# One patch transfer for four channels, planes staged by quarters and written by the queue that reads them, and one flat loop of matmuls

### What does this kernel compute?

```python
def _L0_conv_ref(x, filters, w1, b1):
    xr = x.reshape(Bb * C, 1, Hh, Ww)
    kern = filters.reshape(SO * 2, 1, K, K)              # 24 filters, real and imaginary, 15x15
    feat = conv(xr, kern, padding=7).reshape(Bb, C, SO, 2, Hh, Ww)
    mag = jnp.sqrt(feat[:, :, :, 0] ** 2 + feat[:, :, :, 1] ** 2)
    mag = jnp.swapaxes(mag, -1, -2).reshape(Bb, C * SO, Hh, Ww)
    y = jnp.einsum('oc,bchw->bohw', w1, mag) + b1[None, :, None, None]
    return (y - mean(y)) / jnp.sqrt(var(y) + 1e-05)
x = x + _L0_conv_ref(_gn(x), ...)
x = x + _L1_conv_ref(_gn(x), ...)   # 5x5 convolution, reflect padding
x = x + _L2_conv_ref(_gn(x), ...)   # 3x3 depthwise, kernels made from pooled x
x = x + _L3_conv_ref(_gn(x), ...)   # 16x16 Hartley modes
```

### What does the change do?

Each patch of a body now comes in one PX and one PD transfer instead of four each: the planes in DRAM are laid out by group, copy and channel, so that a partition's four channels are one run. The planes are staged by quarters (16 rows of X, 20 of D) in two halves of HS that take turns. SyncE's queue, not GpSimd's, writes them: 12 writes for a quarter, two (or four) behind the patches of each of the first six bodies of an earlier group, as `STORED` lists. For group 0, eight channels are written first and the other 24 after two bodies. Image 1 is loaded whole, early. On TensorE the loop is flat over pairs, rotated by one period; the order of matmuls in a pair stays. `py` is cleared by VectorE instead of by the first product of a group. The loops of SyncE are unrolled.

```diff
 COPIES = 16
-DQ = QR * ROW
-DCOPY = NQ * DQ + 8
-DRUN = QR * ROW - 4
+DQ = QR * ROW + 16
+DRUN = (SLOTS - 1) * DQ + QR * ROW - 4
 XT = 4 * ROW + 8
-XCOPY = HR // 8 * XT
-XRUN = XT + 4 * ROW - 4
-HALF = HR // 2
-HX = 0
-HD = HALF * ROW
-HSCOLS = HD + (HALF + 4) * ROW + 16
+XQ = 2 * XT
+XRUN = (SLOTS - 1) * XQ + XT + 4 * ROW - 4
+DROWS = QR + 4
+HD = QR * ROW + 16
+STAGE = HD + DROWS * ROW + 24
+HSCOLS = 2 * STAGE
+WRITES = 12
...
+STORED = {0: [1], 1: [2], 2: [3], 3: [4, 5], 4: [6], 5: [7], 6: [8, 9], 7: [10], 8: [11], 9: [12, 13], 10: [14],
+          11: [15]}
...
-        PD = sb("PD", [P, 2, SLOTS, QR * ROW], F16, s0)
-        PX = sb("PX", [P, 2, SLOTS, 2 * XT], F16, s0)
+        PD = sb("PD", [P, 2, SLOTS, DQ], F16, s0)
+        PX = sb("PX", [P, 2, SLOTS, XQ], F16, s0)
...
+        def staging(n):
+            at = n % 2 * STAGE
+            return (HS[:, at:at + QR * ROW].rearrange("p (r h w) -> p r h w", h=2, w=PADW),
+                    HS[:, at + HD:at + HD + DROWS * ROW].rearrange("p (r h w) -> p r h w", h=2, w=PADW))
...
-        planes_d = nc.dram_tensor("planes_d", [P, COPIES, DCOPY], F16)
-        planes_x = nc.dram_tensor("planes_x", [P, COPIES, XCOPY], F16)
-        def diff_to(b, g, r0, r1):
+        planes_d = nc.dram_tensor("planes_d", [NG, COPIES, C * DQ], F16)
+        planes_x = nc.dram_tensor("planes_x", [NG, COPIES, C * XQ], F16)
+        def store_of(n, i, c0=0, c1=C):
+            g = i % 4
             a, e = g // 2, g % 2
...
+            copy = n * COPIES + 4 * (2 * (1 - a) + 1 - e)
+            at = (32 * g + c0) * HSCOLS + n % 2 * STAGE + (1 - a) * ROW + 1 - e
+            if i < 8:
+                t = i // 4
+                return (bass.AP(planes_x, (copy * C + c0) * XQ + t * XT, [[XQ, c1 - c0], [C * XQ, 4], [1, XT]]),
+                        bass.AP(HS, at + 8 * t * ROW, [[HSCOLS, c1 - c0], [ROW, 4], [1, XT]]))
+            return (bass.AP(planes_d, (copy * C + c0) * DQ, [[DQ, c1 - c0], [C * DQ, 4], [1, DQ]]),
+                    bass.AP(HS, at + HD, [[HSCOLS, c1 - c0], [ROW, 4], [1, DQ]]))
+        def stored(n):
+            return 16 * WRITES * (n // 2 + 1)
...
+            sp.dma_start(X[:, NPIX:2 * NPIX], xt[:, NPIX:2 * NPIX]).then_inc(xt_in, 16)
...
+            for i in range(8):
+                dst, src = store_of(0, i, 0, AHEAD_C)
+                sp.dma_start(dst, src).then_inc(first_planes, 16)
+            def patches(n, cq):
+                ab, done = cq % 2, 6 * (n * CQ + cq) + AHEAD - 6
                 sp.wait_ge(m2_done, done)
-                for s in range(SLOTS):
-                    at = c2 * (2 * SLOTS * COPIES * XCOPY) + q * (2 * XT) + (b * C + ab * SLOTS + s) * COPIES * XCOPY
-                    sp.dma_start(PX[:, ab, s, 0:XRUN], bass.AP(planes_x, at, [[XCOPY, COPIES], [1, 8], [1, XRUN]])
-                                 ).then_inc(rows_in[ab], 16)
+                sp.dma_start(PX[:, ab, :, :].rearrange("p s n -> p (s n)")[:, 0:XRUN],
+                             bass.AP(planes_x, (n * COPIES * C + cq * SLOTS) * XQ, [[C * XQ, COPIES], [1, 8], [1, XRUN]])
+                             ).then_inc(rows_in[ab], 16)
                 sp.wait_ge(conv_done, done)
-                for s in range(SLOTS):
-                    at = c2 * (2 * SLOTS * COPIES * DCOPY) + q * DQ + (b * C + ab * SLOTS + s) * COPIES * DCOPY
-                    sp.dma_start(PD[:, ab, s, 0:DRUN], bass.AP(planes_d, at, [[DCOPY, COPIES], [1, 8], [1, DRUN]])
-                                 ).then_inc(diff_in[ab], 16)
-            sp.wait_ge(first_planes, 16 * 12)
-            for b, q0, q1 in [(0, 0, 1), (0, 1, NQ)] + [(b, 0, NQ) for b in range(1, B - 1)] + \
-                    [(B - 1, 0, 1), (B - 1, 1, NQ)]:
-                if (b, q0) != (0, 0):
-                    sp.wait_ge(planes_out, planes_stored(b + 1))
-                if (b, q0) == (B - 1, 0):
-                    sp.wait_ge(lw_split, 1)
-                with sp.Fori(q0, q1) as q:
-                    with sp.Fori(0, PAIRS) as c2:
-                        for ab in range(2):
-                            patches(b, q, c2, ab)
...
+                sp.dma_start(PD[:, ab, :, :].rearrange("p s n -> p (s n)")[:, 0:DRUN],
+                             bass.AP(planes_d, (n * COPIES * C + cq * SLOTS) * DQ, [[C * DQ, COPIES], [1, 8], [1, DRUN]])
+                             ).then_inc(diff_in[ab], 16)
+            def store(n, i):
+                if i == 0:
+                    sp.wait_ge(staged, n)
+                dst, src = store_of(n, i)
+                sp.dma_start(dst, src).then_inc(planes_out[n % 2], 16)
+            sp.wait_ge(first_planes, 16 * WRITES)
+            for n in range(NG):
+                writes = [(q, i) for q in STORED.get(n, []) for i in range(WRITES)]
+                each = len(writes) // 6
+                for cq in range(CQ):
+                    if (n, cq) == (0, 2) or (n and cq == 0):
+                        sp.wait_ge(planes_out[n % 2], stored(n))
+                    patches(n, cq)
+                    if (n, cq) == (0, 1):
+                        for i in range(WRITES):
+                            dst, src = store_of(0, i, AHEAD_C, C)
+                            sp.dma_start(dst, src).then_inc(planes_out[0], 16)
+                    if n == 0:
+                        for later in range(2, B):
+                            part = slice(later * NPIX + cq * CHUNK, later * NPIX + (cq + 1) * CHUNK)
+                            sp.dma_start(X[:, part], xt[:, part]).then_inc(xt_in, 16)
...
+                    for q, i in writes[cq * each:(cq + 1) * each]:
+                        store(q, i)
...
-            def stage(b, x0, x1, d0, d1):
-                base = x0 // HALF * HALF
-                xb = X[:, b * NPIX:(b + 1) * NPIX].rearrange("p (r w) -> p r w", w=WR)
-                rows = slice(x0 - base, x1 - base)
-                link(nc.gpsimd.tensor_copy(hx[:, rows, 0, 4:4 + WR], xb[:, x0:x1, :]))
-                nc.gpsimd.tensor_tensor(hx[:, rows, 1, 4:4 + WR], xb[:, x0:x1, :], hx[:, rows, 0, 4:4 + WR],
-                                        ALU.subtract)
-                at = base - 4
-                r0, r1 = max(d0, 0), min(d1, HR - 4)
-                if d0 < 0:
+            def stage(n):
+                xb = X[:, n // NQ * NPIX:(n // NQ + 1) * NPIX].rearrange("p (r w) -> p r w", w=WR)
+                hx, hd = staging(n)
+                r0 = n % NQ * QR
+                if n >= 2:
+                    gp.wait_ge(planes_out[n % 2], stored(n - 2))
...
+            stage(1)
+            gp.wait_ge(first_planes, 16 * WRITES)
+            stage(2)
+            stage(3)
...
-                for half in range(2):
-                    gp.wait_ge(planes_out, planes_stored(b) + half * 16 * 20)
-                    if half:
-                        stage(b, HALF, HR, HALF - 4, HR)
-                    else:
-                        stage(b, 0, HALF, -4, HALF)
-                    store(b, 4 * half, 4 * half + 4)
+                for n in range(b * NQ, (b + 1) * NQ):
+                    stage(n)
...
+            def opening(I, it, g=None, job=0):
+                high(I, 0)
+                seed(I, 0)
+                if job:
+                    norm_sums(*JOB_AT[job][0:2], JOB_AT[job][0])
+                if g is not None:
+                    ve.wait_ge(y_out, g + 1)
+                    nc.vector.memset(py[:, :, :].rearrange("p h n -> p (h n)"), 0.0)
+                mix_weights(I, it)
+                power(I, 0)
+                low(I, 0)
...
-                    if first:
-                        pe.wait_ge(y_out, g + 1)
-                    if job:
-                        stats(*JOB_AT[job][0:2], to=py[:, 0, :])
-                        pe.wait_ge(sums_taken, JOB_AT[job][0])
...
-                                                    start=first and m == 0 and i == 0, stop=m == 2 and i == 2,
+                                                    start=False, stop=m == 2 and i == 2,
...
-            def pair(g, I, first=False, job=0):
-                for p in range(PERIODS):
-                    period(I, p)
-                    mix(g, I, p // 2, p % 2, first, job)
+            def pair(I):
+                for m in range(PERIODS):
+                    mix(I, m // 2, m % 2)
+                    period(I, m + 1)
             common(-1, 2, 0)
-            for p in range(2, PERIODS):
+            for p in range(2, PERIODS + 1):
                 period(-1, p)
             pe.wait_ge(w1_split, 1)
-            for run, (g0, g1) in enumerate(RUNS):
-                with pe.Fori(g0, g1) as g:
-                    pair(g, g * PAIRS, True, g0 if g0 in JOB_AT else 0)
-                    with pe.Fori(1, PAIRS) as it:
-                        pair(g, g * PAIRS + it)
-            g = NG - 1
-            pair(g, g * PAIRS, True)
-            with pe.Fori(1, PAIRS - 1) as it:
-                pair(g, it + g * PAIRS)
-            period(NI - 1, 0)
-            mix(g, NI - 1, 0, 0)
```

(106 more changed lines are left out.)

53 lines of the change are left out of this document (14 added, 39 removed).

### Where does the old version spend its time?

The page is one execution under the profiler, slowest core; times in us unless marked ns, Lnnn a source line. Parts: engine busy times, 40 slices in busy tenths (PEclk is TensorE's granted clock), DMA queues, the critical chain, the costliest instruction groups (busy, mean ns, idle before and its releaser), DMA issues.

```text
span 2793.6 us, 84869 instructions
## 1 busy us (share of the span) xinstructions
PE 2395.8 (86%) x35147; PEld 1212.1 (43%) x35147; DVE 2019.8 (72%) x2526; ACT 1433.8 (51%) x1620; POOL 402.4 (14%) x288
## 2 busy tenths in 40 slices
PE   2689976665799988989898899979999799998969
PEld 1244532232355544445454454435454355543524
DVE  4658976565587777777776677787777776787874
ACT  2457743343576766667676677657677421120300
POOL 4400056555000000000000000030000031211020
PEclk9899988778899999999999999989999899998989
DMA  8999979888788989889898989969899210001204
GB/s 238 295 250 232 240 219 245 219 223 234 219 242 213 243 209 239 208 212 241 210 239 211 221 233 247 255 167 236 212 241 238 88 76 1 1 1 38 84 30 166
DMA packets 177929, 531.55 MB, mean 190 GB/s; under 512 B 21040, under 2 KB 22224, under 8 KB 172624
## 3 DMA queue, kind: packets, MB, share of 16 engines
q1 hardware_dynamic: 166800, 476.05, 64.3%
q0 software_dynamic: 10368, 50.42, 7.2%
q10 hardware_dynamic: 576, 2.23, 0.4%
HBM read 466.45 MB, written 62.16 MB: 189 GB/s over the span
## 4 chain that ended last, share of the span: by engine, by line
PE 63%; DVE 15%; DMA 10%; issue 6%; SPq 4%; ACT 1%; POOL 1%; DVEq 0%; ACTq 0%
PE pc L1290 27%; PE pp L1290 14%; DMA PD<-planes_d 9%; PE py L1341 8%; PE pc L1394 8%; DVE sR L890 3%; DVE mhl L910 3%; PE pc L1477 3%; PE pc L1512 2%; SPq L423 2%; DVE mhl L904 2%; SPq L418 2%; DVE bst L780 1%; DVE X L1105 1%; PE py L1394 1%
## 5 line engine op out<-in xcount | busy, mean ns | idle before, releaser
L1290 PE MATMUL pc<-PD,fwx 128*32 128x512 f16 x12288 | 801.9, 391 | 143.5 <-DMA PD<-planes_d 95.3
L1290 PEld LDWEIGHTS pc<-PD,fwx 128*32 128x32 f16 x12288 | 367.5, 97 | 482.4 <-issue 114.2
L1290 PE MATMUL pc<-PX,fwx 128*32 128x512 f16 x6144 | 452.9, 391 | 111.7 <-issue 79.3
L890 DVE TENSOR_TENSOR sR<-sR,sI 128x1024 f32<-128x1024 f32 x384 | 504.0, 1313 | 0.7 <-ACT sI L696 0.2
L687 ACT ACTIVATE sR<-pc 128x1024 f32<-128x1024 f32 x256 | 262.8, 1027 | 459.2 <-PE pc L1290 453.2
L910 DVE TENSOR_TENSOR mhl<-sR,mhl 128x1024 f16<-128x1024 f32 x384 | 492.4, 1282 | 0.0
L904 DVE CAST mhl<-sR 128x1024 f16<-128x1024 f32 x384 | 314.8, 820 | 230.2 <-PE py L1341 137.6
L680 ACT ACTIVATE sR<-sR 128x1024 f32<-128x1024 f32 x384 | 403.0, 1049 | 81.3 <-DVE sR L890 81.1
L1290 PE MATMUL pp<-PD,fwx 128*32 128x512 f16 x6144 | 407.5, 392 | 11.0 <-issue 6.5
L1341 PE MATMUL py<-mhl,w1x 128*32 128x512 f16 x4608 | 335.2, 388 | 45.1 <-DVE mhl L910 37.7
L883 DVE COPY pc<-pc 128x512 f32<-128x512 f32 x256 | 178.1, 696 | 180.0 <-PE pc L1290 179.9
(11 more groups left out here) (188 smaller groups left out, 2163.5 us busy)
## 6 DMA issues: line engine op xcount, KB each, us to landing
PD<-planes_d SPq DMA_DIRECT2D x512, 543.0 KB, 9.3
PX<-planes_x SPq DMA_DIRECT2D x512, 273.0 KB, 4.3
planes_d<-HS POOLq DMA_DIRECT2D x16, 1089.2 KB, 17.5
planes_x<-HS POOLq DMA_DIRECT2D x120, 138.0 KB, 11.2
planes_d<-HS POOLq DMA_DIRECT2D x12, 1088.8 KB, 17.7
HS<-basis SPq DMA_DIRECT2D x32, 256.0 KB, 2.6
out<-X SPq DMA_DIRECT2D x32, 256.0 KB, 2.0
X<-xt SPq DMA_DIRECT2D x24, 256.0 KB, 17.9
```

Of the source, the lines that this page charges most:

```text
L890: nc.vector.tensor_tensor(to, to, sI[:, :], ALU.add).then_inc(power_done, 1)
L1290: last = nc.tensor.matmul(to[32 * s:32 * s + 32, :], fwx[:, ab, product, wt, q, ri, :], source(s)[:, :, :, h * PADW:h * PADW + WR], start= ...
```

### What were the times without the change?

| | us |
|---|---|
| time, median of 3 (range) | 2793.92 (2779.73 to 2804.51) |
| profiled execution: own time, span | 2795.4, 2793.6 |
| TensorE matmuls busy, share | 2395.8, 86% |
| VectorE busy, share | 2019.8, 72% |
| ScalarE, GpSimd busy, share | 1433.8, 51%; 402.4, 14% |
| mean granted TensorE clock | 0.943 |
| layer 0 patch products, first to last start | about 43 to 2184 |
| a PD transfer (543 KB), issue to landing, median of 512 | 9.3 |
| a PX transfer (273 KB), issue to landing, median of 512 | 4.3 |
| VectorE `mhl` subtraction (line 910), mean of 384 | 1.282 |
| DMA: read from and written to HBM | 466.45 MB, 62.16 MB |

### Did it help?

The kernel now needs 2.1% more time.

The changed kernel took 2853.85 us (median of four runs, 2845.25 to 2878.0) against 2795.65 us: the ratio is 1.0206, with a 95% interval of 1.0167 to 1.0246. It is slower by 2%. The profiled execution took 2852.41 us, with a span of 2850.6 us.

The account below looks back on a forecast made before the run. Where GpSimd idles, TensorE was taken to bound layer 0 (94% busy), with the DMA engines nearly as full. The sum was 2794 - 90 (writes) - 90 (loop) - 10 (transfers) = 2604, say 2605 us, range 2490 to 2725.

Parts of the forecast that it names:

- spreading the writes: Layer 0, 340 to 1000 us: plane writes spread over twelve groups fill free DMA time; about half of 176 us back, 90 us.
- the flat loop: TensorE's loop in layer 0: removes most of about 95 us of issue waits at group changes; 90 us counted.
- fewer transfers: Patch transfers, startup included: a fourfold smaller number helps the refill a little; 10 us counted.
- 7 to 13% of free time: DMA engines in layer 0: the free part, from shares of 0.93 and 0.87, which the spread writes were to fill.
- 176 lost us: Layer 0, 340 to 1000 us: 8,152 matmuls take 660 us, against 484 us at the steady pace.
- the 14 us of a quarter's writes: Layer 0: a quarter's writes, about 3.3 MB at 233 GB/s, need some 14 us, more than a group has free.
- The rival that the prediction named: Layer 0: writes ahead of patches in one queue fully exposed, 62 MB cost 267 us; about 2885 us; chance of slower 0.07.
- the 36.8 us of waits for issue: TensorE, 800 us of layer 0: five waits, up to 7.6 us each; about 95 us over some 2100 us.

Follow-up runs that it names:

- run 24: Not a label: part of "the two run 24,860 and 25,153 matmuls", where run is a verb; 24,860 belongs to the two transfers of 64 plain rows, 2982.61 us.

### Why was the prediction wrong?

The prediction was 2605 us, from 2794 us before and three gains: 90 us from spreading the writes, 90 us from the flat loop, 10 us from fewer transfers. The measured time was 2854 us, against 2796 us before in the same runs.

**The step that failed is the last and smallest one: that a fourfold smaller number of patch transfers helps the refill a little, 10 us.** It cost 198 us. With one transfer a patch put back to four and all else as changed, the kernel took 2655 us instead of 2854. This is the main cause of the result: with one transfer for four channels, 17.5 KB go into one partition in one run, and the DMA engines, full, move only 218 GB/s of patches (23.98 MB in 110 us at a share of 1.01). At 218 GB/s the 6.73 MB of a pair take 30.9 us, while TensorE's undisturbed pace is 27.4 us (six periods of 4.57 us). The prediction had given the engines 7 to 13% of free time, from their shares of 0.93 and 0.87, and taken their rate as fixed; the same edit lowered the rate and filled them.

**Why it is slow.** Neither the place of the planes in DRAM (2652 us in four transfers with the old order of the copies, 2840 us in one with the copies padded), nor how often a byte is read (2653 us in four transfers and 2848 us in one, with no byte read twice), nor the length of a run by itself (2873 us with short runs that fill one partition after the other) decides. What the runs point to is the partitions that the engines write at one time. With a plain source of 128 rows, in one transfer with the same long runs, the kernel took 2648 us and the engines were 64% busy; a packet of 17.5 KB took 0.65 us, against 1.35 us in the change. With the same rows in two transfers of 64 partitions the engines were full at 218 GB/s, and it took 2983 us. (Of its 129 us above the change, an estimated 101 us are a slow start that belongs to its first group alone; from 300 to 2000 us the two run 24,860 and 25,153 matmuls.) The Trainium skill, "SBUF — State Buffer", section "Door 1: The DMA port swizzle", says that partitions 0 to 63 reach 8 of 16 ports, at most about 218 GB/s. The 64-partition kernel agrees, at 218 GB/s, and the change and two kernels whose transfers fill 16 partitions each, every eighth one, run at that rate as well (216 to 220). So the reading that fits all runs is that a source of 16 copies times 8 shifts makes the engines meet on half of the ways into SBUF, for as long as a run lasts, and that short runs let them drift apart where a transfer covers all 128 partitions. Which engine wrote which partition is not in the trace, so this last part is inferred.

**Spreading the writes, 90 us: the size came out, and part of that is luck.** The kernel before with the flat loop alone took 2745 us; with the quarter staging, the new planes and the writes in the reading queue as well, but four transfers, 2655 us. The difference is 89 us, for all these edits together; the spreading was not run by itself. It came as forecast in kind: from 340 to 1000 us, where the planes had been written, 10,664 matmuls ran instead of 8,610, and from 1000 to 2000 us, where writes stand now, 16,616 instead of 17,156. But that about half of the 176 lost us would come back was a guess: the 14 us of a quarter's writes were called more than a group has free, and 7 to 13% of a group's 120 us are 8 to 16 us.

The rival that the prediction named, 2885 us with the writes fully exposed and the DMA engines setting the pace, comes near the measured time, and the engines do set the pace. But its cause is not the one that was found: with four transfers the writes are in the same queue, the kernel took 2655 us, and TensorE waited for difference patches 7.7 us in all from 250 to 1900 us.

**The flat loop, 90 us: right in kind, too large.** Alone it gave 58 us (interval of the ratio 0.9756 to 0.9849, that is 42 to 68 us of 2802). The prediction had scaled the 36.8 us of waits for issue that it read from 1000 to 1800 us up to 95 us for a stage of 2100 us. The trace of the kernel before has only 58.0 us of them from 340 us to the end of the stage, in eight waits, and none of that kind after 1800 us.

With the sizes that were measured, these two gains are 147 us instead of 180; the sign was lost to the transfers alone.

### What carries over to other kernels?

Merging transfers is not free of cost: look first at the pattern of source and destination, which can decide the partitions that are written at one time, and at the GB/s that the engines reach when their share is 1.0, not at the count of transfers. A share of 0.9 is not 10% of free time if the same edit changes the rate. Where the source is not plain rows (here 16 copies times 8 shifts), try short runs in transfers that still cover all 128 partitions: half a channel for each transfer, 2.2 KB, gave 2635 us, 5.8% below the kernel before and 7.7% below the change.

### What did the runs show of the hardware that was not expected?

- One transfer of 2187 KB took 18.1 us from issue to landing with a source of 16 times 8 rows, and 8.8 us with a source of 128 plain rows, with as many bytes and the same runs and destination (medians). The Trainium skill, "DMA: Bandwidth & Descriptors", section "Rules for kernel authors", advises to coalesce many small transfers into one large one, and calls those under 64 KB mostly overhead. The four transfers here had 543 KB each, and one in their place cost 198 us: the advice doesn't carry over to them.
- In transfers that cover all 128 partitions, the time falls steadily with the run of a difference patch, while the transfers become more: 17.5 KB 2854 us, 8.8 KB 2741 us, 4.3 KB 2655 us, 2.2 KB 2635 us. In transfers of 16 partitions, runs of 17.5 and 4.3 KB took 2850 and 2873 us.
- The kernel with two transfers of 64 partitions reads its first group from 8 copies times 8 shifts a transfer. In its first 300 us the DMA engines moved 150 GB/s at a share of only 0.63, against 222 GB/s at 0.92 in the change. No run takes this apart.
- Open: with runs of 4.3 KB the DMA engines were 91.5% busy in 110 us near the end of the stage in the kernel before, and 98.7% in the change with four transfers, at nearly the same MB (26.43 and 26.12). No run tells why.
